# Joining the expert pass and the sum of both choices into one program, in a two-layer Mamba and mixture-of-experts kernel

## The edit

The sum becomes a class, `Combine`, whose instructions follow the experts' own in the same program, with no barrier between. SyncE waits for the semaphores of the result stores and then issues twenty loads (two single groups, then pairs, each choice apart) with no waits between them, into the space of the up-weights `w1`, which are no longer read; the next parameters are loaded after them. The second choice's scaled sum is written in place. VectorE adds group g-2 to `X` while group g is mixed (before: g-1), and the interleaved norm is shifted with it. The last layer's stores are of 6, 6, 4 and 2 groups, not three of 6. The heads of the norm (`vector_heads`) come last, not first. The parameters' space `wp` stays allocated throughout, and the routing's and experts' small buffers lie in it. At the start of the experts, VectorE stages the first two weight tiles before it copies the first tokens (`move_x`), not after.

```diff
-    def __init__(self, nc, m, L, ctx, new, eps, bank, ready, tok=None):
+    def __init__(self, nc, m, L, ctx, new, eps, bank, ready, tok=None, space=None):
         self.nc, self.m, self.eps, self.bank, self.ready, self.tok = nc, m, eps, bank, ready, tok
         self.NB = 2 * BATCH if tok else 6
         self.W = TOK // self.NB
         self.IN = SIDE if tok else P
         self.sem = {k: new(f"{L}_{k}") for k in ("mean", "cent", "sq", "var", "ln", "rstd", "norm")}
-        self.sq = ctx.enter_context(nc.sbuf_tensor(f"{L}_sq", [P, 2, 2, self.W], F32))
-        self.rs = ctx.enter_context(nc.sbuf_tensor(f"{L}_rs", [P, 3, self.W], F32))
+        if space is None:
+            space = ctx.enter_context(nc.sbuf_tensor(f"{L}_space", [P, 7 * self.W], F32))[:]
+        self.sq = space[:, 0:4 * self.W].rearrange("p (b i w) -> p b i w", b=2, i=2)
+        self.rs = space[:, 4 * self.W:7 * self.W].rearrange("p (b w) -> p b w", b=3)
...
-        g8 = sb("g8", [P, NQ, E])
-        lg2 = sb("lg2", [P, 2, NQ, E])
+        g8 = m["wp"][:, 0:NQ * E].rearrange("p (q e) -> p q e", e=E)
+        lg2 = m["wp"][:, NQ * E:3 * NQ * E].rearrange("p (s q e) -> p s q e", s=2, e=E)
...
-        big = sb("big", [P, 2 * KD * E])
+        big = m["wp"][:, 3 * NQ * E:3 * NQ * E + 2 * KD * E]
...
-def experts(nc, m, L, w1, w2, loaded, F, gated):
+GOT = (1, 1) + (2,) * ((NQ - 2) // 2)
+SENT = (6, 6, 4, 2)
+LAG = 2
+LATE_P, LATE_D, LATE_A = LAG - 1, LAG, LAG + 1
+class Combine:
+    def __init__(self, nc, m, L, ctx, new, space, stored, out=None, then=None):
+        self.nc, self.m, self.out, self.stored = nc, m, out, stored
+        self.got = space[:, 0:2 * NQ * D].rearrange("p (q s d) -> p q s d", s=2, d=D)
+        self.s_got = [new(f"{L}_got{k}") for k in range(len(GOT))]
+        self.s_out = new(f"{L}_sent")
+        self.sem = {k: new(f"{L}_{k}") for k in "scaled mixed turned added".split()}
+        self.norm, self.loads = None, ()
+        if then:
+            eps, tok, self.loads = then
+            self.norm = Norm(nc, m, f"{L}n", ctx, new, eps, 4, lambda eng, q: self.added(eng, self.groups(q)), tok,
+                             space[:, 2 * NQ * D:2 * NQ * D + 7 * (TOK // (2 * BATCH))])
+    def groups(self, q):
+        return -(-(q + 1) * self.norm.W // P)
+    def added(self, eng, n):
+        wait(eng, self.sem["added"], n)
+    def after(self, g, late):
+        steps = range(self.norm.steps) if self.norm else ()
+        return [q for q in steps if min(self.groups(q) + late, NQ + LAG - 1) == g]
+    def x(self, q):
+        return self.m["X"][:, :, q * P:(q + 1) * P]
+    def turned_ps(self, q):
+        return self.m["ps"][:, q % 4, 0:D].rearrange("p (i t) -> p i t", i=2)
+    def sync(self, sp):
+        for s, count in self.stored:
+            sp.wait_ge(s, count)
+        ys = self.m["ys"][0:2 * TOK, :].rearrange("(s q p) d -> p q s d", s=2, p=P)
+        q = 0
+        for k, n in enumerate(GOT):
+            for c in range(2):
+                sp.dma_start(self.got[:, q:q + n, c, :], ys[:, q:q + n, c, :]).then_inc(self.s_got[k], 16)
+            q += n
+        for dst, src, s in self.loads:
+            sp.dma_start(dst, src).then_inc(s, 16)
+        if self.out is not None:
+            q = 0
+            for n in SENT:
+                self.added(sp, q + n)
+                sp.dma_start(self.out[:, :, q * P:(q + n) * P], self.m["X"][:, :, q * P:(q + n) * P]
+                             ).then_inc(self.s_out, 16)
+                q += n
+            sp.wait_ge(self.s_out, 16 * len(SENT))
+    def scalar(self, act):
+        nc, sem = self.nc, self.sem
+        if self.norm:
+            nc.scalar.preload_act_table_set(EXP_LN)
+        arrives = [k for k, n in enumerate(GOT) for _ in range(n)]
+        for g in range(NQ + LAG):
+            if g < NQ:
+                act.wait_ge(self.s_got[arrives[g]], 32)
+                first = self.got[:, g, 0, :]
+                nc.scalar.activation(first, first, ACT.Copy, scale=self.m["p01"][:, 0, g:g + 1]).then_inc(sem["scaled"], 1)
+            for n in self.after(g, LATE_A):
+                self.norm.scalar(act, n)
+    def vector(self, dve):
+        nc, sem = self.nc, self.sem
+        for g in range(NQ + LAG):
+            if g < NQ:
+                dve.wait_ge(sem["scaled"], g + 1)
+                second = self.got[:, g, 1, :]
+                nc.vector.scalar_tensor_tensor(out=second, in0=second, scalar=self.m["p01"][:, 1, g:g + 1],
+                                               in1=self.got[:, g, 0, :], op0=ALU.mult, op1=ALU.add
+                                               ).then_inc(sem["mixed"], 1)
+            b = g - LAG
+            if b >= 0:
+                dve.wait_ge(sem["turned"], b + 1)
+                nc.vector.tensor_tensor(self.x(b), self.x(b), self.turned_ps(b), ALU.add).then_inc(sem["added"], 1)
+            for n in self.after(g, LATE_D):
+                self.norm.vector(dve, n)
+        if self.norm:
+            self.norm.vector_heads(dve)
+    def tensor(self, pe):
+        nc, sem, ident = self.nc, self.sem, self.m["ident"]
+        for g in range(NQ + LAG):
+            if g < NQ:
+                pe.wait_ge(sem["mixed"], g + 1)
+                if g > 3:
+                    self.added(pe, g - 3)
+                for i in range(2):
+                    mm = nc.tensor.transpose(self.turned_ps(g)[:, i], self.got[:, g, 1, i * P:(i + 1) * P], ident[:])
+                mm.then_inc(sem["turned"], 1)
+            for n in self.after(g, LATE_P):
+                self.norm.tensor(pe, n)
+def experts(nc, m, L, w1, w2, loaded, F, gated, out=None, then=None):
...
-        xr = sb("xr", [P, 2, 2, D])
+        xr = m["wp"][:, 0:4 * D].rearrange("p (r h d) -> p r h d", r=2, h=2)
+        yt = m["wp"][:, 4 * D:8 * D].rearrange("p (r h d) -> p r h d", r=2, h=2)
         xT = sb("xT", [P, 2, 2, 2, TS])
         hT = sb("hT", [P, 2, 2, HB, TS])
         gl = sb("gl", [P, 2, 2, HB, TS]) if gated else None
-        yt = sb("yt", [P, 2, 2, D])
...
+        stored = [(s_y[r], 16 * sum(tiles(k) for k in range(r, KD, 2))) for r in range(2)]
+        combine = Combine(nc, m, f"{L}s", ctx, new, w1[:].rearrange("p e i f -> p (e i f)"), stored, out, then)
         block = ctx.enter_context(nc.Block())
-        def tiles(k):
-            return KT % 2 if isinstance(k, int) and k == KD - 1 and KT % 2 else 2
+        @block.sync
+        def _(sp):
+            combine.sync(sp)
...
-            for r in range(2):
-                pool.wait_ge(s_y[r], 16 * sum(tiles(k) for k in range(r, KD, 2)))
+            for s, count in stored:
+                pool.wait_ge(s, count)
...
+            combine.tensor(pe)
...
+            combine.scalar(act)
...
-            move_x(0, 0)
             for s in loaded[0::2]:
                 dve.wait_ge(s, 16)
             for h in range(2):
                 stage(0, h)
+            move_x(0, 0)
             loop(dve, body)
-LATE_P, LATE_D, LATE_A = 0, 1, 2
-def combine(nc, m, L, out=None, then=None):
-    X, ps = m["X"], m["ps"]
-    NB, G = 4, 6
-    with ExitStack() as ctx:
-        new = ctx.enter_context(semaphores(nc))
-        got = ctx.enter_context(nc.sbuf_tensor(f"{L}_got", [P, NB, 2, D], F32))
-        mix = ctx.enter_context(nc.sbuf_tensor(f"{L}_mix", [P, NB, 2, D], F32))
-        s_got = [new(f"{L}_got{k}") for k in range(NB)]
-        s_out = new(f"{L}_stored")
-        sem = {k: new(f"{L}_{k}") for k in "scaled mixed turned added".split()}
-        def groups(q):
-            return -(-(q + 1) * norm.W // P)
-        def ready(eng, q):
-            eng.wait_ge(sem["added"], groups(q))
-        norm, loads = None, ()
-        if then:
-            eps, tok, loads = then
-            norm = Norm(nc, m, f"{L}n", ctx, new, eps, 4, ready, tok)
-        def after(g, late):
-            return [q for q in range(norm.steps) if min(groups(q) + late, NQ) == g] if norm else []
-        block = ctx.enter_context(nc.Block())
-        @block.sync
-        def _(sp):
-            for dst, src, s in loads:
-                sp.dma_start(dst, src).then_inc(s, 16)
-            ys = m["ys"][0:2 * TOK, :].rearrange("(s q p) d -> q p s d", s=2, p=P)
-            for q in range(NQ):
-                wait(sp, sem["mixed"], q - NB + 1)
-                sp.dma_start(got[:, q % NB, :, :], ys[q]).then_inc(s_got[q % NB], 16)
-            if out is not None:
-                for q in range(0, NQ, G):
-                    sp.wait_ge(sem["added"], q + G)
-                    sp.dma_start(out[:, :, q * P:(q + G) * P], X[:, :, q * P:(q + G) * P]).then_inc(s_out, 16)
-                sp.wait_ge(s_out, 16 * (NQ // G))
-        @block.scalar
-        def _(act):
-            if norm:
-                nc.scalar.preload_act_table_set(EXP_LN)
-            for q in range(NQ + 1):
-                if q < NQ:
-                    act.wait_ge(s_got[q % NB], 16 * (q // NB + 1))
-                    wait(act, sem["mixed"], q - NB + 1)
```

(63 more changed lines are left out.)

## The program it belongs to

```python
x = x + _L0_conv_ref(_ln_c(x), ...)            # Mamba block on a 48 x 48 pixel shuffle
t = _to_tokens(x)
t = t + _L0_ffn_ref(_ln_t(t), gate_w, w1, w2)  # 8 experts, the best two of each token
x = _from_tokens(t, x)
...                                            # layer 1 the same, its experts gated
# in the experts of layer 0 (comb holds the two chosen experts' weights, else 0):
for e in range(E):
    h = jax.nn.gelu(xf @ w1[e].T, approximate=False)
    out = out + comb_f[:, e:e + 1] * (h @ w2[e].T)
```

## The kernel as it stood

| | |
|---|---|
| time, median of 3 | 1814.1 us (1814.0 to 1817.07) |
| the profiled execution | 1818.06 us, its span 1816.2 us |
| busy share of the span | PE 78%, DVE 67%, POOL 64%, ACT 52% |
| last expert matmul to the sum's first transpose, layer 0 | 905.08 to 924.72 us |
| the sum and norm of layer 0, first scaling to last norm product | 923.64 to 962.44 us |
| boundary between routing and experts, layer 0 (last of VectorE to first of ScalarE) | 580.80 to 581.77 us |
| first load of results to first scaling, layer 1 | 1785.44 to 1788.10 us |
| loads `L1s_got`, 256 KB each, issue to landing | 3.9 us (median) |
| indirect stores of results, issue to landing | 2.4 us (median) |
| parameters `L_wp`, 1302 KB, issue to landing | 6.3 us (median) |
| stores to `out`, 768 KB each, issue to landing | 4.9 us (median) |

### One profiled run, no edit

How to read it: one execution, slowest core, us unless ns; L and a number is a source line. 1 busy time by engine, 2 the same in 40 slices (tenths; PEclk the granted TensorE clock), 3 DMA queues, 4 the chain that set the end, 5 groups by cost and what they waited for, 6 DMA issues and landing times. The chain is left out here.

```text
span 1816.2 us, 27155 instructions
## 1 busy us (share of the span) xinstructions
PE 1420.8 (78%) x7968; PEld 970.8 (53%) x7969; DVE 1211.1 (67%) x1327; ACT 949.2 (52%) x1835; POOL 1155.4 (64%) x740
## 2 busy tenths in 40 slices
PE   7687777877672999999956777777877563999993
PEld 5333333333242999999834333333333243999991
DVE  3799999999946222222143999999999755444443
ACT  5788888888730111111136888888888430111112
POOL 0699999999921344444200999999999801555540
PEclk9899999999975999999968999999999785999995
DMA  2877778687655011111043877778787380111114
GB/s 104 190 162 172 169 164 179 157 176 165 140 238 196 30 35 35 40 35 38 25 135 85 183 164 170 172 164 177 159 176 166 70 330 18 47 46 46 46 41 162
DMA packets 76250, 227.34 MB, mean 125 GB/s; under 512 B 11952, under 2 KB 27696, under 8 KB 66736
## 3 DMA queue, kind: packets, MB, share of 16 engines
q1 hardware_dynamic: 67952, 204.27, 45.8%
q0 software_dynamic: 8256, 22.56, 3.8%
HBM read 187.78 MB, written 38.99 MB: 125 GB/s over the span
## 5 line engine op out<-in xcount | busy, mean ns | idle before, releaser
L635 DVE TENSOR_TENSOR_SCAN L_h<-ps,L_h 128x770 f32<-128x770 f32 x384 | 658.2, 1746 | 25.7 <-ACT ps L519 25.2
L703 POOL TENSOR_TENSOR L_h<-L_h,L_cbq 128x1536 f32<-128x1536 f32 x192 | 607.9, 3180 | 11.5 <-DVE L_h L635 11.5
L519 ACT ACTIVATE ps<-L_dwq,L_negA 128x384 f32<-128x384 f32 x768 | 413.0, 573 | 133.0 <-DVE L_h L635 118.3
L713 POOL TENSOR_TENSOR L_h<-L_dwq,L_cbq 128x1152 f32<-128x1152 f32 x96 | 292.3, 3045 | 33.2 <-DMA L_cbq<-cb_rows 33.2
L382 PE MATMUL ps<-L_h,same 128*32 128x384 f32 x1536 | 186.5, 514 | 73.8 <-POOL L_h L703 73.8
L1167 ACT ACTIVATE L0e_hT<-ps 128x512 f32<-128x512 f32 x86 | 51.4, 597 | 266.7 <-PE ps L1134 266.7
L1184 DVE COPY Xn<-L_w 128x2048 f32 x86 | 107.5, 1252 | 117.5 <-PE ps L1134 108.3
L622 DVE TENSOR_TENSOR L_h<-L_dwq,ps 128x1536 f32<-128x1536 f32 x96 | 166.1, 1730 | 15.6 <-DMA L_dwq<-dw_rows 15.3
L1134 PE MATMUL ps<-L0e_xT,Xn 128*128 128x128 f32 x1376 | 159.0, 277 | 2.8 <-DVE Xn L1184 2.8
L1134 PEld LDWEIGHTS ps<-L0e_xT,Xn 128*128 128x128 f32 x1376 | 158.8, 194 | 4.3 <-issue 3.2
L1134 PE MATMUL ps<-L1e_xT,Xn 128*128 128x128 f32 x1376 | 158.9, 277 | 2.6 <-DVE Xn L1184 2.6
(11 more groups left out here) (283 smaller groups left out, 2097.5 us busy)
## 6 DMA issues: line engine op xcount, KB each, us to landing
L_dwq<-dw_rows SPq DMA_DIRECT2D x192, 384.0 KB, 6.7
L_cbq<-cb_rows SPq DMA_DIRECT2D x192, 288.0 KB, 10.7
dw_rows<-L_dw SPq DMA_DIRECT2D x48, 384.0 KB, 2.3
L_w<-in_up SPq DMA_DIRECT2D x16, 1024.0 KB, 12.0
L_w<-in_down SPq DMA_DIRECT2D x8, 1024.0 KB, 26.6
tok_rows<-Xn SPq DMA_DIRECT2D x6, 768.0 KB, 12.3
L0s_got<-results SPq DMA_DIRECT2D x18, 256.0 KB, 2.9
L1s_got<-results SPq DMA_DIRECT2D x18, 256.0 KB, 3.9
```

The lines of the kernel that those rows point to most:

```text
L519: nc.scalar.activation(da(c), dwq[:, r, c % Q, 0, :], ACT.Exp, scale=negA[:, 0, c:c + 1]).then_inc(sem["da"], 1)
L635: nc.vector.tensor_tensor_scan(h_pair(r, j), da_pair(j), h_pair(r, j), 0.0, ALU.mult, ALU.add).then_inc(sem["scan"], 1)
L703: nc.gpsimd.tensor_tensor(hc[:, Q * k:Q * k + Q, :], driven(r, k), spread(cbq[:, r, k, :]), ALU.mult).then_inc(sem["hc"], 1)
L713: nc.gpsimd.tensor_tensor(driven(r, k)[:, g:Q], dwq[:, r, g:Q, 1, :], cbq[:, r, Q + 3 - k, :].unsqueeze(1).to_broadcast([P, Q - g, T]), AL ...
```

## A guess before measuring

Where the change acts, neither layer was taken as bound by arithmetic; the core idles between programs after each expert pass. Savings of 16 + 3 + 3 + 2 + 3 + 3 = 30 us off 1814.1 us gave 1784 us, range 1776 to 1797 us.

## Measured

The edit saved 1.2% of the run time.

The changed kernel takes 1791.7 us (median of 4, 1790.08 to 1795.14) against 1814.05 us for the kernel before, a ratio of 0.9878 (95% interval 0.9857 to 0.9899). That is 22.4 us less, where 30 us were forecast; it lies inside the range of 1776 to 1797 us. The profiled execution took 1790.4 us, its span is 1788.4 us.

The account below looks back on a forecast made before the run.

Parts of the forecast that it names:

- the program boundary: Between experts and sum, both layers: closing a program holding GpSimd's indirect transfers costs about 8 us per layer, 16 in all.
- The way to no gain that the prediction named: Whole kernel: landing or code fetch keeps the 8 us, larger loads and lag cancel savings; 1815 us; within 0.2% 0.03.
- layer 0's sum: Sum mixed with the norm in layer 0, VectorE nearly full: the larger lag removes perhaps 3 us of short waits.
- Loading the next parameters behind the results and not ahead of them: Start of layer 0's sum: 1302 KB of parameters delay the first scaling to 6.3 us; putting them last saves about 3 us.
- Layer 1's sum: Layer 1, loads to end: issuing all loads at once saves about 3 us, a 256 KB last store about 2 us.
- Copying the first weights ahead of the first tokens: Head of each expert pass: two weight copies, 2.37 us together, hide behind the gather, saving about 1.5 us per layer.

## Looking back

### Why the prediction was right, and where 8 us of it went

**The main cause of the 22 us is the program boundary.** The forecast said that about 8 of the 11 us between the last result store and the next load were the closing of a program with GpSimd's indirect transfers, and not the stores' landing. It holds: joined in one program, the gap from VectorE's last copy of results to the first load went from 12.2 to 3.8 us in both layers, 16.9 us in all. With the sum put back into a program of its own and all else as changed, without the clearing of semaphores between the two, the gap was 11.3 us in both layers and the kernel took 1804.34 us and not 1791.7 us. So 7.5 us a layer come from closing and opening, and 0.9 us are left for clearing semaphores. The other boundaries between programs cost the kernel before 0.7 to 1.4 us of idle time, also after the Mamba blocks in which GpSimd only computes; the two after its indirect transfers cost 9.9 us. After the change the joint program closes in layer 0 with GpSimd idle for 46 us, and 1.7 us pass from the last norm product to the next program's first work, with 0.3 us of small copies in it. So what was slow is either avoided or runs beside the sum. That the transfers are what makes the closing slow rests on this comparison alone, and which step of GpSimd it is no run isolated.

**The way to no gain that the prediction named**, that the stores' landing or the fetch of new code keeps the 8 us, did not happen: the load left 2.5 us after the issue of the last store, and the first group was scaled 2.6 us later. The other half of it, that larger loads and a lag of two groups give back some of the gain, did happen in layer 0's sum, as told below.

**Loading the next parameters behind the results and not ahead of them, forecast 3 us, gave 3.7 us.** The first scaling in layer 0 came 2.6 us after the first load and not 6.3 us. In layer 1, where no parameters stood ahead, it only went from 2.7 to 2.6 us, so the smaller first loads are not the cause.

**Layer 1's sum, forecast 5 us (3 from issuing all loads at once, 2 from a smaller last store), gave 5.5 us, otherwise divided; that the total fits is partly luck.** From the first load to the last addition it fell from 25.0 to 20.1 us, so the loads and the chain gave 4.9 us: in the steady part a pair of groups (512 KB) is scaled each 1.5 us, 350 GB/s, where the first four loads before came a group each 1.0 us. From the last addition to the end it fell only from 5.8 to 5.1 us (the prediction's 6.2 us counts the addition too): the last store of 256 KB still lands 3.6 us after its issue, against 4.9 us for 768 KB, and its issue took 1.5 us of SyncE's queue, right behind the store of 512 KB, where the last one before took 0.5 us.

**The step that failed is layer 0's sum: forecast 3 us faster, measured 3.1 us slower.** The change adds each group to the residual two groups behind the mixing of both choices, where it was one, and shifts the norm with it; the prediction took this longer lag for a cure of VectorE's short waits, in a stage where it called VectorE nearly full. It was not: in the kernel before VectorE was busy for 25.8 of the stage's 38.8 us. Two things were missed. First, with a lag of two an addition stands in VectorE's order behind the mix two groups later, and that mix waits for its load; the loads came in pairs, all queued at once, so the fifth group (of 128 tokens each) was scaled 6.0 us after the first and not 3.8 us. The norm's first step started 9.8 us after the first scaling, before 6.3 us, and that is the whole loss: the rest of the stage took 32.1 us and before 32.5 us. With a lag of one (and the norm's place that goes with it) the stage took 39.4 us, with single loads 39.6 us, with both 38.4 us, against 41.9 us as changed and 38.8 us before. The same code varied by 1.9 us between profiles, so the two together are shown to be the cause, and the share of each only roughly. (Part of this is the other side of the earlier first scaling: from the first load to the last norm product it is 45.1 us before, 44.5 us as changed and 41.0 us with both.) Second, the short waits were for ScalarE's scaling, which stood behind ScalarE's norm work; the change moved that work with the lag and so left the waits. On top of single loads and the lag of one, moving ScalarE's norm work one group back took 2.5 us from the stage (38.4 to 35.8 us, one execution each), and the waits for the scaling behind the first groups were gone. Most of the 3 us were there, but the lag does not reach them.

**Copying the first weights ahead of the first tokens, forecast 1.5 us a layer, gave 0.5 us.** The copies hide behind the gather, but they lengthen it: the first two indirect gathers of layer 0 took 1.92 and 1.54 us beside VectorE's copies and 1.17 and 0.95 us with the old order put back. VectorE's copy of the gathered tokens then started 7.6 us after GpSimd's first instruction and not 6.3 us. The gathers are held and not slowed in proportion: in all eight profiles every gather of over 1.3 us ends 0.12 us or 0.8 to 0.9 us after the end of one of VectorE's weight copies. The Trainium skill, "SBUF — State Buffer", section "SBUF: two separate sides", describes this as GpSimd being locked out of a port pair that it shares with VectorE, so that it "cannot write the descriptors" while VectorE runs an fp32 copy from SBUF to SBUF; the trace agrees (0.75 and 0.6 us more here, and the ends just named).

**The account** (boundaries, parameters, layer 1's sum, layer 0's sum, weights): forecast 16 + 3 + 5 + 3 + 3 = 30 us; measured 16.9 + 3.7 + 5.5 - 3.1 + 1.1 = 24.1 us, less 0.8 us in the expert loops and 0.9 us between layer 0's norm and the next program (the norm's small copies, now last, are 0.3 us of it; the rest is not explained, and it is the same with the sum in a program of its own), 22.4 us. Six of the missing 8 us are layer 0's sum, two the weights; the 2.1 us that the other terms gave above the forecast about pay for the last two losses of 1.7 us. The time fell inside the range because the largest term held.

### What to carry to other kernels

Look for a hole between two programs that is longer than the transfer which it seems to wait for, and compare it with a boundary where GpSimd made no indirect transfers: what is above that may be hidden by letting the next stage follow in the same program behind the semaphores that it needs. When loads lose their pacing, keep the first ones small, because the pipeline starts with the earliest: of the loads of 256 KB half took over 5.9 us to land with all queued, where it was 3.9 us in layer 1 with four in flight. Before lengthening a lag against short waits, read which engine each wait is for: here the work to shift was ScalarE's.

### What the runs showed of the hardware

Closing a program right after GpSimd's indirect stores and opening the next cost 7.5 us above the wait for the stores themselves, in both layers alike; other boundaries idled for 0.7 to 1.4 us. Indirect gathers issued by GpSimd took 1.6 times as long while VectorE copied 128x2048 fp32 tiles within SBUF (1.92 and 1.17 us, 1.54 and 0.95 us), and ended 0.12 us or 0.8 to 0.9 us after such a copy. Queued loads in rows of 1 KB ran at some 350 GB/s (512 KB each 1.5 us), with the first group scaled 2.6 us after the first issue; the fifth group came 6.0 us after the first with pairs of groups queued, and 4.3 us with single groups queued.
